# A decoder layer on one core: zero products in TensorE's waits, a second bank for the projection, late residuals on ScalarE and GpSimd, product tiles of two rounds

## The chip, the core and the metric

The kernel runs on one core of a Trainium2 chip. The time is that of the device for one execution, in microseconds (us). The kernel before takes 216.85 us, the median of three runs (216.04 to 216.9). Its profile was taken from one more execution.

## What is computed

One decoder layer over 8 sequences of 128 positions and 256 channels, in three parts with a residual sum and a layer norm each: attention with 16 query and 4 key heads, a long convolution gated by a second input, and a feed-forward net whose inputs are quantised to 8 bits in groups of 64.

```python
x = x + attn(layernorm(x), Wq, Wk, Wv, Wo)
x = x + xattn(layernorm(x), k, skip, ctx, ctx, 8)
x = x + ffn(layernorm(x), w1, w2, w3)
# xattn: kv = v[:, :, :, None] * ctx[:, :, None]; y = causal_conv(kv, k) + skip * kv
#        out = sum over i of y[i, j] * ctx[i]
# ffn:   h = silu(q(x) @ s(w1).T) * (q(x) @ s(w2).T); out = q(h) @ s(w3).T
# q: round to 8 bits by the largest of a group of 64; s: sign times mean magnitude
```

## The kernel before

Each engine runs its own list of instructions in the order in which it is written (one function per engine: sync, tensor, scalar, vector, gpsimd); semaphores alone tie them together. A sequence is one tile of 128 partitions by 256 channels. A loop over steps `s` pipelines the sequences, and in one step different engines hold different ones.

**Attention**, steps `s` = 1 to 7. TensorE computes the scores of sequence `s` in two halves (`scores`, lines 364 and 366), VectorE takes their row maxima (`maxima`, L939, and two small instructions L949 and L951), TensorE turns these (`t_m`) and computes the transposed scores (`scores_t`), ScalarE the exponentials (`exps`, L715), TensorE the products with the values (`values`, L401), and two steps later the transposition of the attention output (`t_a`), the projection (`project`, L429) and VectorE's residual sum (`residual2`, L969). Meanwhile the queries and keys of sequences two and three ahead are made: ScalarE's scaled copy of the QKV product (`e_qkv`, `raw`), the rotary sum (`terms` on GpSimd, `rope` on VectorE), and the split of each number into three bf16 parts (`hi_parts` and `mids` on ScalarE, `rests` and `lows` on VectorE, L913, L920 and L922). From sequence 2 on a DMA on SP's queue transposes the parts (L275). `pacc`, one PSUM bank, holds the value products, the transposed attention output and the projection in turn; `values(b)` waits for `residual2(b-1)` for that reason. The bank `pproj` holds most QKV products up to step 2 and the convolution's transposed output later.

**Convolution**, 32 rounds of 8 channel groups. GpSimd multiplies pairs of channels into one of four slots of `kv` (`products`, L1311), TensorE multiplies with a Toeplitz tile that a DMA brings (`conv`, L450 to L452, into one of four `ring` banks), VectorE gates two rounds at a time and sums them (`gate_and_sum`, L1002 and L1005). GpSimd also makes the skip terms between the products (`skip_sum`, `skip_share`). The first half's results are transposed in round 20 and 21 (`t_o`, L526) and added by `residual3` (L1074, with the statistics L1077), the second half's in the first feed-forward step.

**Feed-forward**, a sequence per step. TensorE: `t_xq`, `less_xhi`, `up` twice (L573), then `t_h` (L591), `less_hhi`, `down`, `down_low`. VectorE: `hidden` (L1128), `scales_h`, `dequant_h` (L1163), and for a pair of sequences `scales_x` and `dequant_x` (L1091 to L1110). ScalarE: `silu`, the casts, `round_h` (L808), `norm3`. GpSimd: `scale_h` (L1393), `relative_h`.

`keep_warm(bank, n)` issues n products of a tile of zeros with itself, 128x512, into a bank whose content isn't read. Before the change it is called once, at the start, with 12.

## Time and profile before

| | |
|---|---|
| median of three runs | 216.85 us |
| the profiled execution, its time | 216.29 us |
| the profiled execution, its span | 214.5 us |
| TensorE busy | 189.2 us (88%) |
| VectorE busy | 168.9 us (79%) |
| ScalarE busy | 105.5 us (49%) |
| GpSimd busy | 96.3 us (45%) |
| attention, second step to the first round | 26.5 to 93 us |
| convolution | 93 to 149 us |
| feed-forward | 149 us to the end |

The span is from the first to the last instruction of the profile; the time is that of the device, a little more. A busy share says little here, since each engine waits at other places; what ended a wait stands in brackets behind an instruction, and where the engine named had long been done, it was another.

### The profile page before, as it was taken

What the parts mean: (1) busy time and instruction counts of PE and PEld (TensorE: products, weight loads), DVE (VectorE), ACT (ScalarE), POOL (GpSimd) and SP (SyncE); (2) the same over time, 40 slices, a digit from 0 to 9 for tenths busy, and PEclk for the clock granted to TensorE, in tenths of its full rate; (3) what the DMA queues carried; (4) which work ended last, traced back from release to release, by engine and by line L of the source; (5) the groups of instructions that cost most, each with busy time, mean ns of one, the idle gap of its engine ahead of it and who ended that gap; (6) DMA issues with size and microseconds to landing.
All of it is one profiled execution on the core that took longest, in us unless ns stands there. A gap on an engine that the chain in (4) does not pass through costs nothing.

```text
span 214.5 us, 3626 instructions
## 1 busy us (share of the span) xinstructions
PE 189.2 (88%) x1228; PEld 120.7 (56%) x1234; DVE 168.9 (79%) x320; ACT 105.5 (49%) x205; POOL 96.3 (45%) x148
## 2 busy tenths in 40 slices
PE   7788679899889997899998999967877899999994
PEld 2445334455444653476876888854534556666662
DVE  0667881948988768748798999998898899786993
ACT  2378446568567543531129800305154797557551
POOL 5278140303462325464799998920323625332000
PEclk9999955999999999999999999999999999999999
DMA  6999550623606540001232332200000000000002
GB/s 198 344 414 387 164 108 17 122 53 72 108 19 122 28 97 0 5 24 49 73 94 75 100 103 66 85 23 0 0 0 3 3 24 28 23 1 24 28 0 73
DMA packets 25937, 16.95 MB, mean 79 GB/s; under 512 B 16448, under 2 KB 24768, under 8 KB 25920
## 3 DMA queue, kind: packets, MB, share of 16 engines
q1 hardware_dynamic: 25776, 16.19, 27.7%
q10 hardware_dynamic: 144, 0.53, 0.7%
q8 instruction: 10, 0.16, 0.3%
q14 instruction: 7, 0.06, 0.1%
HBM read 11.74 MB, written 1.05 MB: 60 GB/s over the span
## 4 chain that ended last, share of the span: by engine, by line
PE 39%; DVE 34%; issue 13%; POOL 6%; ACT 3%; DMA 2%; SPq 0%; DVEq 0%; POOLq 0%; ACTq 0%
DVE z L1002 4%; PE ring L573 4%; DVE oT L1005 4%; PE ring L450 4%; PE ring L452 3%; PE ring L451 3%; PE pacc L401 3%; DVE nmax L939 3%; DVE ham L1115 3%; DVE pT L1128 2%; PE pacc L429 2%; DMA xs<-x 2%; POOL rot_b L1274 2%; DVE kv L1163 2%; PE ring L364 2%
## 5 line engine op out<-in xcount | busy, mean ns | idle before, releaser
L1311 POOL TENSOR_TENSOR kv<-vT,cT 128x512 f32<-128x512 f32 x32 | 33.6, 1066 | 3.3 <-PE ring L452 3.3
L1393 POOL TENSOR_TENSOR hv<-pT,hrc 128x1024 f32<-128x1024 f32 x6 | 11.4, 1902 | 35.4 <-DVE htop L1137 35.4
L939 DVE TENSOR_REDUCE nmax<-ring 128x8 f32<-128x1024 f32 x16 | 19.5, 1220 | 5.0 <-PE ring L366 5.0
L450 PE MATMUL ring<-kv,toep 128*128 128x256 f32 x64 | 19.9, 393 | 2.7 <-DVE z L1002 1.8
L1002 DVE TENSOR_TENSOR z<-ring,cT 128x1024 f32<-128x1024 f32 (+1 forms) x17 | 19.6, 1151 | 1.0 <-PE ring L452 1.0
L1005 DVE TENSOR_REDUCE oT<-z 128x128 f32<-128x1024 f32 (+1 forms) x17 | 19.7, 1157 | 0.6
L451 PE MATMUL ring<-kv,toep 128*128 128x256 f32 x64 | 19.0, 379 | 0.0
L452 PE MATMUL ring<-kv,toep 128*128 128x256 f32 x64 | 19.0, 379 | 0.0
L715 ACT ACTIVATE pT<-ring 128x1024 f32<-128x1024 f32 x16 | 16.4, 1025 | 4.3 <-PE ring L388 4.3
L1300 POOL TENSOR_TENSOR rs<-ve,half_neg 128x1 f32<-128x1 f32 x8 | 4.9, 617 | 24.0 <-DVE ve L978 24.0
L1128 DVE SCALAR_TENSOR_TENSOR pT<-ring,sw,pT 128x1024 f32<-128x1024 f32 x8 | 10.2, 1280 | 6.1 <-PE ring L573 4.7
L450 PEld LDWEIGHTS ring<-kv,toep 128*128 128x128 f32 x64 | 10.7, 189 | 6.9 <-issue 5.9
L800 ACT ACTIVATE pT<-ring,sw 128x1024 f32<-128x1024 f32 x7 | 7.8, 1116 | 12.1 <-PE ring L573 12.1
L364 PE MATMUL ring<-mask_bf,ident_bf 128*128 128x512 bf16 x32 | 12.7, 398 | 0.6 <-ACT pT L715 0.6
L452 PEld LDWEIGHTS ring<-kv,toep 128*128 128x128 f32 x64 | 12.2, 190 | 1.7
L451 PEld LDWEIGHTS ring<-kv,toep 128*128 128x128 f32 x64 | 12.2, 190 | 1.6
L722 ACT COPY pv<-pacc 128x512 f32<-128x512 f32 x8 | 4.7, 585 | 13.7 <-PE pacc L401 13.7
L1293 POOL TENSOR_TENSOR skc<-skc,vT 128x256 f32<-128x256 f32 x8 | 5.9, 736 | 10.8 <-ACT vT L733 10.2
L831 ACT ACTIVATE w1f<-xs,nb,rs 128x256 f32<-128x256 f32 x8 | 4.3, 599 | 13.0 <-POOL nb L1378 13.0
L1274 POOL TENSOR_TENSOR rot_b<-raw,tab 128x160 f32<-128x160 f32 x16 | 10.2, 656 | 1.0 <-ACT raw L663 1.0
L707 ACT COPY nmT<-pt 128x128 bf16<-128x128 bf16 x16 | 4.2, 265 | 12.9 <-PE pt L374 12.9
L315 PE MATMUL pq_pproj<-wqkv_s,kv 128*128 128x384 f32 x20 | 8.9, 574 | 1.8 <-DVE wqkv_s L888 1.1
(184 smaller groups left out, 476.2 us busy)
## 6 DMA issues: line engine op xcount, KB each, us to landing
toep<-filt SPq DMA_DIRECT2D x32, 128.0 KB, 2.0
cT<-ctx_g SPq DMA_DIRECT2D x2, 512.0 KB, 7.9
w1f<-w1t SPq DMA_DIRECT2D x1, 1024.0 KB, 10.2
w2f<-w2t SPq DMA_DIRECT2D x1, 1024.0 KB, 12.3
w3f<-w3t SPq DMA_DIRECT2D x1, 1024.0 KB, 14.8
out<-res SPq DMA_DIRECT2D x8, 128.0 KB, 1.7
tab<-table ACTq DMA_DIRECT2D x1, 522.0 KB, 4.4
kv<-x_t SPq DMA_DIRECT2D x2, 256.0 KB, 5.4
```

What stands on the lines that cost most here:

```text
L364: mm(bank, ident_bf[:, :], repeat(mask_bf), start=True, stop=False)
L450: mm(ring[:, slot, C:2 * C], toep[:, t % U, P:C], kvs[:, 0, :], start=True, stop=False)
L451: mm(ring[:, slot, C:2 * C], toep[:, t % U, 0:P], kvs[:, 1, :], start=False, stop=True)
L452: mm(ring[:, slot, 0:C], toep[:, t % U, 0:P], kvs[:, 0, :], start=True, stop=True)\
L715: nc.scalar.activation(pT[:, u, 8 * r:8 * r + 8, :].rearrange("p h t -> p (h t)"), src, ACT.Exp)\
L939: V.tensor_reduce(nmax[:, u, heads], ring[:, 2 * r:2 * r + 2, :].rearrange("p g (i k) -> p (g i) k", i=GRP), AX.X, ALU.max, negate=True).t ...
L1002: tt(zt, y, ci, ALU.mult).then_inc(sem("z_ready"), 1)
L1005: V.tensor_reduce(oT[:, half, :, chans].rearrange("p m (r j) -> p r m j", r=rounds), zt.rearrange("p (r m) j i -> p r m j i", r=rounds), A ...
L1128: V.scalar_tensor_tensor(hid[:, u, :], ring[:, 0:2, :].rearrange("p g t -> p (g t)"), sw[:, 1:2], gate[:, u, :], ALU.mult, ALU.mult).then_ ...
L1274: Q.tensor_tensor(ov[:, :, s, :], rv[:, :, 1 - s, :], tv[:, :, s, :], ALU.mult)\
L1311: Q.tensor_tensor(kv[:, t % NSLOT, :, :, :], vi, cj, ALU.mult).then_inc(sem("kv_ready"), 1)
L1393: Q.tensor_tensor(split(hv[:, u, :], NF), split(hid[:, u, :], NF), over(hrc[:, u, :], QG), ALU.mult)\
```

## The change

TensorE gets fifteen zero products more, in groups of 2 to 4, between the QKV products and the second attention step, and a wait for the fifth scaled QKV tile ahead of three of these groups. From sequence 1 on, the transposed attention output and the projection go to `pproj` instead of `pacc` (`out_bank`); `values` waits for the copy of the value products out of `pacc` instead of the residual sum, and `t_a` for the residual sum before it. On VectorE, `rope(3)`, two statistics and their moments go behind the first row maxima of step 1, `lows` behind the second row maxima of each step, `gate_and_sum(0)` ahead of the next to last residual sum, and the last normalisation of the attention output ahead of `norm2`. On ScalarE `mids(2)` goes ahead of the first exponential. GpSimd computes the product tiles of two rounds in one instruction; `conv` waits for the pair, and the pair for both rounds that used its slots. The residual sums of the last four sequences leave VectorE: ScalarE copies the two banks into SBUF (`e_out`, into `res` and `vn`, which are free then), GpSimd adds them (`late_residual`), VectorE keeps the statistics (`late_stats`), behind the next scales. TensorE's first feed-forward step is written out, with `t_xq(1)` ahead of the four `t_o`.

The diff, cut to its lines (the other products are paired in the same way):

```diff
         res = sb("res", [P, 2, C])
+        late = (res[:, :, :].rearrange("p u c -> p (u c)"), vn[:, :, :].rearrange("p u c -> p (u c)"))
...
             return pacc if b in (1, 3, 5) else pproj
+        def out_bank(b):
+            return pproj if b else pacc
...
             def values(b):
                 pe.wait_ge(sem("vaug_ready"), b + 1)
-                if b >= 1:
-                    pe.wait_ge(sem("x2_ready"), b)
+                if b == 0:
+                    pe.wait_ge(sem("raw_ready"), 6)
+                elif b == 1:
+                    pe.wait_ge(sem("x2_ready"), 1)
                 else:
-                    pe.wait_ge(sem("raw_ready"), 6)
+                    pe.wait_ge(sem("pv_ready"), b)
...
             def t_a(b):
                 pe.wait_ge(sem("at_ready"), b + 1)
+                if b == 1:
+                    pe.wait_ge(sem("raw_ready"), B)
+                elif b:
+                    pe.wait_ge(sem("x2_ready"), b)
                 for k in range(CK):
-                    last = tr(pacc[:, k * P:(k + 1) * P], at[:, u, k * P:(k + 1) * P], ident)
+                    last = tr(out_bank(b)[:, k * P:(k + 1) * P], at[:, u, k * P:(k + 1) * P], ident)
...
                 for k in range(CK):
-                    last = mm(pacc[:, 0:C], atT[:, u, k, :], wo_s[:, k, :], start=(k == 0), stop=(k == CK - 1))
+                    last = mm(out_bank(b)[:, 0:C], atT[:, u, k, :], wo_s[:, k, :], start=(k == 0), stop=(k == CK - 1))
...
             def conv(t):
                 pe.wait_ge(sem(f"toep_in{t % U}"), (t // U) * 16 + 16)
-                pe.wait_ge(sem("kv_ready"), t + 1)
+                pe.wait_ge(sem("kv_ready"), t // 2 + 1)
...
             qkv(3)
+            keep_warm(ring[:, 3, :], 3)
             qkv(4)
+            keep_warm(ring[:, 3, :], 2)
...
             t_k(0)
+            keep_warm(ring[:, 3, :], 2)
...
             t_k(1)
+            pe.wait_ge(sem("raw_ready"), 5)
+            keep_warm(pproj, 2)
             t_m(0, 0)
+            keep_warm(pproj, 2)
...
             t_q(1, 1)
+            keep_warm(pproj, 4)
...
             def t_o(b):
...
                 if b < HB:
-                    pe.wait_ge(sem("at_ready"), B)
+                    pe.wait_ge(sem("x2_ready"), B)
...
                 else:
-                    pe.wait_ge(sem("x3_ready"), B // 2)
+                    pe.wait_ge(sem("late_ready"), 2)
...
             pe.wait_ge(sem("sw_ready"), 2)
-            for s in range(B + 2):
+            up(0, 0)
+            up(0, 1)
+            t_xq(1)
+            t_o(HB)
+            t_o(HB + 1)
+            less_xhi(1)
+            t_o(HB + 2)
+            t_o(HB + 3)
+            for s in range(1, B + 2):
...
                 at_step(up, s, 1)
-                if s == 0:
-                    for b in range(HB, B):
-                        t_o(b)
...
             def e_a(b):
...
                     act.wait_ge(sem("proj_ps"), b - 1)
-                copy(atT[:, u, :, :].rearrange("p k t -> p (k t)"), pacc[:, 0:C]).then_inc(sem("atT_ready"), 1)
+                copy(atT[:, u, :, :].rearrange("p k t -> p (k t)"), out_bank(b)[:, 0:C]).then_inc(sem("atT_ready"), 1)
...
             e_m(0, 0)
+            mids(2)
...
             e_qkv(5)
-            mids(2)
...
+            def e_out(pair):
+                act.wait_ge(sem("conv_ps"), 2 * (pair + 1))
+                copy(late[pair - 2], pair_bank(pair)).then_inc(sem("late_ready"), 1)
...
             low_x(0)
-            for s in range(B + 2):
+            silu(0)
+            e_xq(1)
+            e_out(2)
+            low_x(1)
+            e_out(3)
+            for s in range(1, B + 2):
...
             def residual2(b):
                 wait("proj_ps", b + 1)
-                tt(xs[:, b, :], pacc[:, 0:C], xs[:, b, :], ALU.add).then_inc(sem("x2_ready"), 1)
+                tt(xs[:, b, :], out_bank(b)[:, 0:C], xs[:, b, :], ALU.add).then_inc(sem("x2_ready"), 1)
...
             maxima(0, 1)
+            lows(2)
             e_q(1, 1)
-            lows(2)
-            rope(3)
-            stats1_of(6, 7)
-            moments1(4)
...
                 maxima(s, 0)
+                if s == 1:
+                    rope(3)
+                    stats1_of(6, 7)
+                    moments1(4)
...
                 at_step(norm2, s - 3)
-                at_step(lows, s + 2)
...
                 maxima(s, 1)
+                at_step(lows, s + 2)
...
             skip_sums(0)
+            gate_and_sum(0)
...
             moments2(B - 2)
-            gate_and_sum(0)
+            normalise(B - 1)
             norm2(B - 2)
-            normalise(B - 1)
...
                 ts(sw[:, 2:3], pacc[:, 2:3], 2.0 ** -H_LIFT, None, ALU.mult).then_inc(sem("sw_ready"), 1)
+            def late_stats():
+                for b in range(HB, B):
+                    if b % 2 == 0:
+                        wait("x3_ready", b // 2 + 1)
+                    V.bn_stats(st3[:, b, :], xs[:, b, :]).then_inc(sem("st3_ready"), 1)
...
                 at_step(hidden, s)
-                if s == 1:
-                    residual3(3)
...
                     dequant_x(1)
-                    residual3(2)
                 if s == 1:
+                    late_stats()
...
             def products(t):
-                shape = [P, CK * HB, NI, NI]
+                slot, g = t % NSLOT, slice(t % G, t % G + 2)
+                shape = [P, 2 * CK * HB, NI, NI]
...
                 if t >= NSLOT:
-                    gp.wait_ge(sem("conv_done"), t - NSLOT + 1)
-                vi = vT[:, t // G, t % G, :, :].rearrange("p m (o i) -> p m o i", o=1).broadcast_to(shape)
-                cj = cT[:, t // G, t % G, :, :].rearrange("p m (j o) -> p m j o", o=1).broadcast_to(shape)
-                Q.tensor_tensor(kv[:, t % NSLOT, :, :, :], vi, cj, ALU.mult).then_inc(sem("kv_ready"), 1)
+                    gp.wait_ge(sem("conv_done"), t - NSLOT + 2)
+                vi = vT[:, t // G, g, :, :].rearrange("p g m (o i) -> p (g m) o i", o=1).broadcast_to(shape)
+                cj = cT[:, t // G, g, :, :].rearrange("p g m (j o) -> p (g m) j o", o=1).broadcast_to(shape)
+                Q.tensor_tensor(kv[:, slot:slot + 2, :, :, :].rearrange("p s m j i -> p (s m) j i"), vi, cj, ALU.mult)\
+                    .then_inc(sem("kv_ready"), 1)
...
                     products(0)
-                    products(1)
...
             products(2)
-            products(3)
...
             gp.wait_ge(sem("eps_ready"), 3)
-            for t in range(14, ROUNDS):
+            for t in range(14, ROUNDS, 2):
                 products(t)
-                if t % 2 and t < 26:
-                    skip_share((t - 15) // 2 + 2)
+                if t < 26:
+                    skip_share((t - 14) // 2 + 2)
...
+            def late_residual(pair):
+                gp.wait_ge(sem("late_ready"), pair - 1)
+                both = xs[:, 2 * pair:2 * pair + 2, :].rearrange("p b c -> p (b c)")
+                Q.tensor_tensor(both, late[pair - 2], both, ALU.add).then_inc(sem("x3_ready"), 1)
...
                     out_scale(s)
+                if s == 0:
+                    late_residual(2)
+                    late_residual(3)
```

TensorE, from the sixth QKV product to the second step's first scores: `qk` parts are turned, `blank` is the tile of zeros. Before:

```order
L329 MATMUL pq_pproj<-ident_bf,qk 103x128 x8
L336 MATMUL pt<-ident_bf,qk 103x128 x4
L374 MATMUL pt<-ident_bf,nm_parts 128x128
L383 MATMUL ring<-qkT 128x512 x2
L345 MATMUL ring<-ident_bf,mask_bf 64x4x64 x4
L388 MATMUL ring<-nmT,sel_bf 128x128 x8
L329 MATMUL pq_pproj<-ident_bf,qk 103x128 x8
```

and now:

```order
L333 MATMUL pq_pproj<-ident_bf,qk 103x128 x8
L340 MATMUL pt<-ident_bf,qk 103x128 x4
L467 MATMUL pq_pproj<-blank 128x512 x2
L378 MATMUL pt<-ident_bf,nm_parts 128x128
L467 MATMUL pq_pproj<-blank 128x512 x2
L387 MATMUL ring<-qkT 128x512 x2
L349 MATMUL ring<-ident_bf,mask_bf 64x4x64 x4
L392 MATMUL ring<-nmT,sel_bf 128x128 x8
L333 MATMUL pq_pproj<-ident_bf,qk 103x128 x8
L467 MATMUL pq_pproj<-blank 128x512 x4
```

Eight of the zero products stand in this stretch, the last four right ahead of the second step's first scores.

VectorE, from the second pair's `xv` (scaled x) on: `xs` holds the residual stream, `pT` the hidden tile, `hi` and `kv` its rounded and dequantised form. Before:

```order
L1099 TENSOR_TENSOR xv<-w1f,xrc 128x512
L1110 SCALAR_TENSOR_TENSOR w2f<-xv,xsc_up 128x512
L1074 TENSOR_TENSOR xs<-pq_pproj,xs 128x512
L1077 BN_STATS st<-xs 128x6 x2
L1128 SCALAR_TENSOR_TENSOR pT<-ring,sw,pT 128x1024
L1074 TENSOR_TENSOR xs<-pq_pproj,xs 128x512
L1077 BN_STATS st<-xs 128x6 x2
L1163 SCALAR_TENSOR_TENSOR kv<-hi,hrel 128x1024
```

and now:

```order
L1137 TENSOR_TENSOR xv<-w1f,xrc 128x512
L1148 SCALAR_TENSOR_TENSOR w2f<-xv,xsc_up 128x512
L1166 SCALAR_TENSOR_TENSOR pT<-ring,sw,pT 128x1024
L1201 SCALAR_TENSOR_TENSOR kv<-hi,hrel 128x1024
L1153 TENSOR_REDUCE ham<-pT 128x16
L1156 TENSOR_SCALAR hsc<-ham 128x16
L1158 RECIPROCAL hrc<-hsc 128x16
L1175 TENSOR_REDUCE htop<-hsc 128x1
L1177 TENSOR_REDUCE hinv<-hrc 128x1
L1107 BN_STATS st<-xs 128x6 x4
```

Both residual sums and the four statistics have left the place between the x scales and the dequantised tile; the statistics now come behind the next scales.

GpSimd, in rounds 4 to 9: `kv` are the product tiles, `rs` the second layer norm's factor, `skc` the skip terms. Before:

```order
L1311 TENSOR_TENSOR kv<-vT,cT 128x512 x2
L1300 TENSOR_TENSOR rs<-ve,half_neg 128x1
L1311 TENSOR_TENSOR kv<-vT,cT 128x512 x2
L1288 TENSOR_TENSOR skc<-cT,skip_b 128x2x128
L1293 TENSOR_TENSOR skc<-skc,vT 128x2x128
L1317 TENSOR_TENSOR skc<-cT,wsk 128x8x32
L1311 TENSOR_TENSOR kv<-vT,cT 128x512
L1300 TENSOR_TENSOR rs<-ve,half_neg 128x1
L1311 TENSOR_TENSOR kv<-vT,cT 128x512
```

and now:

```order
L1348 TENSOR_TENSOR kv<-vT,cT 128x1024
L1336 TENSOR_TENSOR rs<-ve,half_neg 128x1
L1348 TENSOR_TENSOR kv<-vT,cT 128x1024
L1324 TENSOR_TENSOR skc<-cT,skip_b 128x2x128
L1329 TENSOR_TENSOR skc<-skc,vT 128x2x128
L1355 TENSOR_TENSOR skc<-cT,wsk 128x8x32
L1348 TENSOR_TENSOR kv<-vT,cT 128x1024
L1336 TENSOR_TENSOR rs<-ve,half_neg 128x1
```

Each pair of product instructions is one of twice the size, and the factor of the last sequence now comes behind both rounds of a pair.

## Rows read from the trace of the kernel before

**Rows 1.** The page: granted TensorE clock in tenths, forty slices of the span.

```profile
PEclk9999955999999999999999999999999999999999
```

**Rows 2.** Busy time by stretch: us, busy and count by engine, granted clock, DMA.

```profile
23.10:26.50 3.40, 2.07 (x23) 1.08 (x23) 2.60 (x5) 1.64 (x4) 0.00 (x0) 1.00 0.29 90
26.50:36.80 10.30, 9.16 (x45) 4.00 (x46) 5.15 (x15) 5.25 (x16) 2.98 (x5) 0.50 0.35 65
...
26.54:38.65 12.11, 11.00 (x63) 4.66 (x63) 6.00 (x16) 6.14 (x16) 2.98 (x5) 0.58 0.36 68
38.65:47.70 9.05, 8.50 (x76) 4.62 (x73) 5.95 (x14) 5.78 (x14) 2.00 (x4) 1.00 0.39 74
...
65.18:73.26 8.08, 7.64 (x72) 4.24 (x70) 6.66 (x16) 5.57 (x15) 2.14 (x3) 1.00 0.49 85
```

**Rows 3.** Instructions in order of time, TensorE: start, us, line, output<-inputs, [idle before<-releaser].

```profile
1.19 5.15 PE L457 MATMUL ring<-blank 128*128 128x512 bf16 x12 [1.19 <-DVE blank L1009]
...
10.12 1.45 PE L315 MATMUL pacc<-wqkv_s,kv 128*128 128x384 f32 x4
...
26.54 0.59 PE L364 MATMUL ring<-mask_bf,ident_bf 128*128 128x512 bf16 x1 [0.63 <-ACT pT L715]
...
31.84 2.88 PE L315 MATMUL pq_pproj<-wqkv_s,kv 128*128 128x384 f32 x4
```

**Rows 4.** The same view, VectorE and ScalarE, second attention step.

```profile
28.43 0.75 DVE L876 BATCH_NORM_STATS2 st<-xs 128x6 f32<-128x256 f32 x2
...
29.50 1.22 DVE L939 TENSOR_REDUCE nmax<-ring 128x8 f32<-128x1024 f32 x1
...
32.24 1.03 ACT L715 ACTIVATE pT<-ring 128x1024 f32<-128x1024 f32 x1
```

**Rows 5.** The same view, TensorE and VectorE, around the value products.

```profile
55.20 1.07 PE L401 MATMUL pacc<-pT,vaug 128*32 128x512 f32 x8 [0.55 <-POOL vaug L1258]
...
45.09 0.43 DVE L920 TENSOR_TENSOR qk<-rest,qk 128x256 bf16<-128x256 f32 x1 [2.18 <-ACT qk L692]
...
54.69 0.41 DVE L969 TENSOR_TENSOR xs<-pacc,xs 128x256 f32<-128x256 f32 x1
...
57.56 1.22 DVE L939 TENSOR_REDUCE nmax<-ring 128x8 f32<-128x1024 f32 x1 [0.42 <-PE ring L366]
```

**Rows 6.** The same view, GpSimd and VectorE, last attention step.

```profile
82.83 2.09 POOL L1311 TENSOR_TENSOR kv<-vT,cT 128x512 f32<-128x512 f32 x2
...
83.95 0.98 DVE L951 TENSOR_TENSOR nm_parts<-nmax,nm_parts 128x8 bf16<-128x8 f32 x1
...
86.97 1.15 DVE L985 TENSOR_SCALAR vn<-xs,mv,rs 128x256 f32<-128x256 f32 x1 [0.66 <-POOL rs L1300]
```

**Rows 7.** The page's groups: GpSimd's large products (busy, mean ns | idle before).

```profile
L1311 POOL TENSOR_TENSOR kv<-vT,cT 128x512 f32<-128x512 f32 x32 | 33.6, 1066 | 3.3 <-PE ring L452 3.3
L1393 POOL TENSOR_TENSOR hv<-pT,hrc 128x1024 f32<-128x1024 f32 x6 | 11.4, 1902 | 35.4 <-DVE htop L1137 35.4
```

**Rows 8.** Instructions in order of time, convolution rounds, TensorE and VectorE.

```profile
115.00 0.67 PE L450 MATMUL ring<-kv,toep 128*128 128x256 f32 x2 [0.63 <-issue]
...
96.93 0.42 DVE L969 TENSOR_TENSOR xs<-pacc,xs 128x256 f32<-128x256 f32 x1 [2.69 <-PE pacc L429]
...
117.86 1.23 DVE L1002 TENSOR_TENSOR z<-ring,cT 128x1024 f32<-128x1024 f32 x1 [0.98 <-PE ring L452]
```

**Rows 9.** The same view, first feed-forward steps, VectorE, ScalarE and TensorE.

```profile
157.35 0.68 DVE L1074 TENSOR_TENSOR xs<-pq_pproj,xs 128x512 f32<-128x512 f32 x1
...
161.31 1.21 DVE L1163 SCALAR_TENSOR_TENSOR kv<-hi,hrel 128x1024 f32<-128x1024 int8 x1
...
158.98 1.05 ACT L808 CAST hi<-hv 128x1024 int8<-128x1024 f32 x1
...
162.57 1.09 PE L591 MATMUL pq_pproj<-tab,kv 128*128 128x128 f32 x8 [1.53 <-DVE kv L1163]
```

**Rows 10.** The page's groups: a ScalarE copy of 128x512 out of PSUM.

```profile
L722 ACT COPY pv<-pacc 128x512 f32<-128x512 f32 x8 | 4.7, 585 | 13.7 <-PE pacc L401 13.7
```

5 lines of the change are left out of this document (removed).

## The prediction

> **What bounds the kernel now.** I read the page's slices first: the reader is to see that the granted TensorE clock stands at a half in two of the forty slices and at full in all others [rows 1]. Then the busy times by stretch: in 26.50 to 36.80 us the granted clock is 0.50, the 1.2 GHz level, and TensorE is busy 9.16 of 10.30 us; in the 3.40 us ahead of it TensorE was busy 2.07 us only, at full clock [rows 2]. So the fall followed a thin stretch, and in what came after it TensorE was the bound. Then the instructions in order of time, per engine, for three places: the attention steps (one per sequence, 8 to 9 us), the convolution rounds, the first feed-forward steps. In the attention steps at full clock TensorE is busy 7.64 of 8.08 us [rows 2]; it is the bound, with short waits for VectorE. In the convolution the bound passes from GpSimd (TensorE idles 0.63 us ahead of a round, VectorE 0.98 us ahead of the next gating) to VectorE from 117.86 us on [rows 8]. In the feed-forward start VectorE sets the pace, and TensorE waits 1.53 us for it [rows 9].
>
> **The change part by part.** The sum is made against the profiled execution: span 214.5 us, time 216.29 us, so 1.79 us lie around the span. The median of the runs is 216.85 us, 0.56 above it.
>
> **Zero products and the order of the second step.** Fifteen products of 128x512 are put into TensorE's waits between 14 and 27 us. One costs 0.43 us at the lower level (twelve took 5.15 us) [rows 3], so about 0.22 us at full clock: 3.2 us of work, nearly all in waits that are there anyway. The last four (0.87 us) stand in the 0.63 us wait ahead of the second step's scores [rows 3], so about 0.2 us sticks out. The wait that comes with them, for the fifth scaled QKV tile, was met long before. In the thin stretch of 3.40 us nearly five of the fifteen fall, about 1.0 us, which takes TensorE from 2.07 to about 3.1 us busy there. That idle zeros count as work is seen at the start, where twelve of them are all that TensorE did: the QKV products after them run at full speed (a tile's four passes in 1.45 us, where the tile in the slow stretch took 2.88 us) [rows 3]. I take it that the clock holds.
>
> At full clock the step now taking 12.11 us (26.54 to 38.65) comes under what its neighbours show: 8.08 us where VectorE has least to do, 9.05 us for the next one, which also carries a QKV product [rows 2]. That is a gain of 3.1 to 4.0 us. I take 8.4 us, nearer the lower end: in this step the change also moves a rotary sum and the last statistics behind the row maxima. Today the statistics (0.75 us, and small pieces) run from 28.43 us and the maxima of 1.22 us start behind them at 29.50 us, a good 1.0 us after they could [rows 4]. What is late next is ScalarE: the split of that rotary sum stands ahead of the second exponential on its queue, so the exponential, today at 32.24 us [rows 4], comes earlier by about 1 us only and not by 2. Gain 12.11 - 8.4 = 3.7 us.
>
> **Bank change, and the low parts after the maxima.** The value products of two steps wait 0.55 us each; the page of the trace names GpSimd, but what ended it is the residual sum at 54.69 + 0.41 us [rows 5]. With the projection in another bank this wait goes, at most 2 x 0.55 = 1.1 us. Against it, the subtraction of the low parts (0.43 us and a small one after it, together 0.6 us) [rows 5] now stands between two row maxima. VectorE had 0.42 us to spare there [rows 5], so up to four steps can lose 0.2 us and one, which had no such wait, 0.4 us. The DMA transpose starts later by as much, but its tile is needed more than a step after. I take 0, between -0.5 and +1.1 us. In the last step the value products no longer wait for a residual sum either; that is before a stretch bound by GpSimd and VectorE, where it is lost: 0.
>
> **Product tiles of two rounds.** Sixteen instructions of 128x1024 replace 32 of 1.066 us. The nearest row is another 128x1024 product on GpSimd, 1.902 us [rows 7]; the other end is twice the old one, 2.13 us. I take 1.90: 16 x 0.23 = 3.7 us less GpSimd work, which is on the path only where GpSimd leads, in rounds 10 to 20, and no more of it than the waits of 0.63 and 0.98 us there [rows 8]: at best +0.9 us. The price: a round can't start on half a pair, and a product waits until both rounds of the old pair are done. Worse, VectorE instructions of some kinds stand still while GpSimd's runs. A subtraction of 8 elements a partition took 0.98 us and ended with the second product of a pair, at 82.83 + 2.09 us; the normalisation at 86.97 us took 1.15 us [rows 6]. A waiting VectorE instruction gets in between two products; with one instruction of 1.90 us it waits up to 0.84 us longer. At the two places shown this costs some 0.25 us of path in the last attention step. In the rounds I expect one such wait, at the last normalisation, which eats the +0.9. I take -0.2 us for this part, between -1.7 and +0.9.
>
> The Trainium skill, SBUF — State Buffer, § Who interferes with whom, states that whichever of VectorE (two SBUF inputs or a two-port mode) and GpSimd issues first holds their shared ports for the whole instruction. The two VectorE rows agree with that; it speaks against longer instructions. The GPSIMD Engine Reference, § Elementwise — side-by-side cycle accounting, gives about 2.6 cycles of 1.2 GHz an element for two inputs; by that, an estimate, the pair takes 2.2 us and the sum would be near 213; the row of 1.90 us is the one I use.
>
> **Sums ahead of residuals.** The first gating goes into 2.69 us in which VectorE waits today [rows 8]; what it displaces has slack: 0.
>
> **Late residuals.** Two residual sums (0.68 us each) [rows 9] and four statistics (0.75 us a pair) [rows 4] stand on VectorE between the scaling of the second pair and the first dequantised hidden tile, which starts at 161.31 us and for which TensorE waits 1.53 us [rows 9]. 2 x (0.68 + 0.75) = 2.9 us leave that place; 1.5 us of it (the statistics) comes back behind the next scales. ScalarE gets two copies of 128x512 (0.585 us) [rows 10] and GpSimd two sums of 128x512 (1.07 us each by the nearest row) [rows 7], both in waits of theirs. Not all of it counts: the dequantised tile also needs ScalarE's rounding, which runs 158.98 + 1.05 = 160.03 us [rows 9] behind work that the change leaves where it is. So VectorE can start at 160.1 instead of 161.31 us: 1.2 us, and the later steps follow this one. The bound below is 0.1 us, if GpSimd's 1.07 us gets in ahead of the dequantisation of the second x pair and holds it; above, 1.4.
>
> **Sum.** 3.7 + 0 - 0.2 + 0 + 1.2 = 4.7 us. From the profiled execution 211.6 us, from the median 212.15; I say 212.0 us.
>
> **The rivals.** (1) The clock falls all the same, in that stretch or one later. For it: the added work leaves gaps, and the clock at 0.50 outlasted several fairly busy stretches; against it: the gaps shrink to a third. Then the reordering alone gives about 1.2 us of the 3.7, and the time is 212.0 + 2.5 = 214.5 us. (2) The residual sums on GpSimd hold up VectorE and the double products cost their worst: 1.1 + 1.5 us are lost, 214.6 us; the rows speak against both at once, since VectorE's request stands first in the order of today. One of the two alone gives 213.1 to 213.5. (3) Slower: VectorE standing behind the double products all through. By the code nine VectorE instructions from the last attention step to the end of the rounds are of the kinds that waited (four small ones behind the last two row maxima, the last three normalisations, two at the first x scales); if each stood 0.84 us longer and on the path, that is 7.6 us, and the time is 212.0 + 7.4 = 219.4 us. It decides the sign from seven of the nine on; the trace shows a wait of this size at few places, and in the rounds VectorE's large instructions, which don't wait, come between. The rule of SBUF — State Buffer in the Trainium skill would give just this if GpSimd always issued first. (4) The pair granularity doesn't do what it says: the instruction takes 2.13 us and GpSimd leads for longer; about 0.7 us lost, 212.7.
>
> **How the numbers follow.** A change of 0.5% is 1.1 us, about what a measurement of this kernel can tell from none. Forecast (with rival 4 in its range, 210.3 to 213.0): 0.66. Rival 1: 0.15, of which a fifth ends within 0.5% of before. Rival 2: 0.13, of which a fifth likewise. Rival 3: 0.06, nearly all slower. So faster 0.87, same 0.08, slower 0.05. The range takes in the bounds (the favourable ends of the attention and feed-forward terms take 2.0 us off) and rivals 1 and 2 up to their middle: 210.0 to 214.8 us.
>
> **What would show it.** Granted clock 1.00 over 26 to 37 us and the second step near 8.4 us; if it reads 0.5 anywhere there, the first term is wrong. The gating that today starts at 117.86 us some 3.5 us earlier. GpSimd's pair at 1.90 us. TensorE's 1.53 us wait ahead of the first hidden transposition shorter by 1.2 us or so. VectorE's small casts and normalisations over 1.2 us in the rounds would speak for rival 3. A QKV-to-convolution stretch that is no shorter than before would make the whole prediction wrong.

## The result, and the profile after

The changed kernel took 215.99 us (median of 20 runs, 213.18 to 218.34). Run beside it, the kernel before took 216.44 us (20 runs, 215.37 to 217.09). The ratio of the comparison is 0.993, with a 95% interval of 0.990 to 0.996: a gain of 0.4 to 1.0%, where 2.2% was forecast. The forecast was wrong; the time lies above its range. The profiled execution of the changed kernel took 218.06 us, its span is 216.2 us. The ratio leaves out the executions that took over 1.5% more than the fastest: of the changed kernel eight of 20, with mean clocks of 0.968 to 0.976, the profiled one among them, and the median of the other twelve is 215.17 us. The profile is used here for where things stand and how long each takes; what it costs at full clock is read from other runs.

The page shows first where the clock stands. This is the granted TensorE clock in forty slices, as in [rows 1]:

```profile
PEclk9999999999997998599999999999999999999999
```

The half-speed slices at 26 to 37 us are gone, and two new dips stand later. Busy times by stretch (us; busy and count by engine; granted clock; DMA), to be read beside [rows 2]:

```profile
26.81:34.75 7.94, 7.15 (x64) 3.16 (x62) 4.49 (x12) 5.06 (x13) 2.90 (x5) 1.00 0.44 85
...
62.00:67.00 5.00, 3.87 (x43) 1.99 (x40) 4.44 (x12) 3.50 (x10) 1.43 (x3) 1.00 0.68 131
67.00:71.00 4.00, 4.00 (x22) 2.41 (x22) 1.69 (x3) 1.47 (x4) 0.71 (x2) 0.57 0.02 4
...
82.50:84.50 2.00, 0.63 (x9) 0.36 (x4) 1.93 (x5) 0.62 (x2) 0.83 (x1) 0.97 0.00 0
84.50:91.50 7.00, 7.00 (x38) 3.35 (x36) 3.77 (x6) 1.86 (x3) 2.46 (x2) 0.52 0.00 1
```

The second step takes 7.94 us at full clock, where it took 12.11. But the clock now falls towards its lower level of 1.2 GHz twice (granted clock 0.57 and 0.52 over the two stretches), behind stretches in which TensorE was busy 3.87 of 5.00 us and 0.63 of 2.00 us. In each stretch after a fall TensorE has no gap at all: it is the bound.

To cut the kernel into stages I use five events that both programs have: the second row maxima of the first sequence, the first ones of the third and of the eighth, the first convolution round, and the first hidden product. Instructions in order of time (start, us, engine, line), VectorE and TensorE, the kernel before:

```profile
23.59 1.22 DVE L939 TENSOR_REDUCE nmax<-ring 128x8 f32<-128x1024 f32 x1
39.81 1.22 DVE L939 TENSOR_REDUCE nmax<-ring 128x8 f32<-128x1024 f32 x1
82.43 1.22 DVE L939 TENSOR_REDUCE nmax<-ring 128x8 f32<-128x1024 f32 x1 [0.61 <-PE ring L366]
92.95 0.48 PE L450 MATMUL ring<-kv,toep 128*128 128x256 f32 x1
150.70 1.28 DVE L1128 SCALAR_TENSOR_TENSOR pT<-ring,sw,pT 128x1024 f32<-128x1024 f32 x1 [1.22 <-PE ring L573]
```

And the changed kernel:

```profile
23.80 1.21 DVE L970 TENSOR_REDUCE nmax<-ring 128x8 f32<-128x1024 f32 x1
36.27 1.22 DVE L970 TENSOR_REDUCE nmax<-ring 128x8 f32<-128x1024 f32 x1
80.99 1.22 DVE L970 TENSOR_REDUCE nmax<-ring 128x8 f32<-128x1024 f32 x1 [0.62 <-PE ring L370]
94.72 0.48 PE L460 MATMUL ring<-kv,toep 128*128 128x256 f32 x1
152.29 1.28 DVE L1166 SCALAR_TENSOR_TENSOR pT<-ring,sw,pT 128x1024 f32<-128x1024 f32 x1 [1.23 <-PE ring L590]
```

| stage, us | before | after | after, no fall in the stage |
|---|---|---|---|
| to the second step's end | 39.81 | 36.27 | |
| of it, from the first sequence's second maxima | 16.22 | 12.47 | 12.47 |
| third to seventh step | 42.62 | 44.72 | 43.14 (run with single products) |
| last step | 10.52 | 13.73 | 10.58 (run with lows back) |
| rounds, to the first hidden product | 57.75 | 57.57 | 57.57 |
| feed-forward part, to the end of the span | 63.8 | 63.9 | 63.9 |

The last column takes two values from experiments told below. The same events there, first with single products (36.06 and 79.20 us), then with lows back:

```profile
36.06 1.22 DVE L970 TENSOR_REDUCE nmax<-ring 128x8 f32<-128x1024 f32 x1
79.20 1.23 DVE L970 TENSOR_REDUCE nmax<-ring 128x8 f32<-128x1024 f32 x1 [0.62 <-PE ring L370]
...
35.64 1.22 DVE L970 TENSOR_REDUCE nmax<-ring 128x8 f32<-128x1024 f32 x1
77.83 1.23 DVE L970 TENSOR_REDUCE nmax<-ring 128x8 f32<-128x1024 f32 x1 [0.62 <-PE ring L370]
88.41 0.48 PE L460 MATMUL ring<-kv,toep 128*128 128x256 f32 x1
```

The first gain of 3.75 us came. The two falls give back 1.6 and 3.2 us (fourth column against third), the third to seventh step are 0.5 us longer even at full clock, and the feed-forward part gained nothing.

### The profile page after: what moved, and what is told of

Its sections match the earlier page's. It is cut to its first block, busy times and chain, and to the rows that moved or that the text cites. A ratio compares the mean times of both kernels' runs of the same rounds, so it can differ in the third digit from the quotient of the medians.

```text
span 216.2 us, 3641 instructions
## 1 busy us (share of the span) xinstructions
PE 193.5 (89%) x1249; PEld 122.4 (57%) x1249; DVE 168.4 (78%) x318; ACT 106.7 (49%) x207; POOL 96.7 (45%) x134
## 4 chain that ended last, share of the span: by engine, by line
PE 47%; DVE 36%; POOL 6%; issue 5%; ACT 3%; DVEq 0%; POOLq 0%
DVE nmax L970 6%; DVE z L1033 4%; PE ring L590 4%; DVE oT L1036 4%; PE pq_pproj L439 4%; PE ring L370 3%; PE ring L368 3%; PE ring L467 3%; POOL kv L1348 3%; DVE ham L1153 3%; PE pq_pproj L319 3%; PE ring L460 3%; DVE kv L1201 2%; PE ring L387 2%; PE pacc L407 2%
## 5 line engine op out<-in xcount | busy, mean ns | idle before, releaser
L1348 POOL TENSOR_TENSOR kv<-vT,cT 128x1024 f32<-128x1024 f32 x16 | 31.2, 1952 | 5.9 <-PE ring L462 5.8
L368 PE MATMUL ring<-mask_bf,ident_bf 128*128 128x512 bf16 x32 | 13.2, 413 | 0.0
L1201 DVE SCALAR_TENSOR_TENSOR kv<-hi,hrel 128x1024 f32<-128x1024 int8 (+1 forms) x9 | 9.8, 1100 | 1.6 <-ACT hi L830 1.4
L1286 POOL TENSOR_TENSOR rs<-ve,half_neg 128x2 f32<-128x2 f32 (+1 forms) x5 | 3.6, 726 | 15.6 <-DVE ve L915 9.9
L370 PEld LDWEIGHTS ring<-qkT 103*128 103x128 bf16 x96 | 7.8, 102 | 3.9 <-issue 0.8
```

Source lines behind the costliest of these rows:

```text
L368: mm(bank, ident_bf[:, :], repeat(mask_bf), start=True, stop=False)
L370: last = mm(bank[:, i * P:(i + 1) * P], qT(b)[0:STK, g * GRP + i, :], kT(b)[0:STK, g, :], start=False, stop=(i == GRP - 1))
L1201: V.scalar_tensor_tensor(split(hq[:, u, cols], NF // pieces), split(hi8[:, u, cols], NF // pieces), -QB, over(hrel[:, u, groups], QG), ALU ...
L1348: Q.tensor_tensor(kv[:, slot:slot + 2, :, :, :].rearrange("p s m j i -> p (s m) j i"), vi, cj, ALU.mult)\
```

## Experiments

Fourteen kernels. Each time is a median over its runs; the kernel before took 216.3 to 216.9 us beside them. In 85 executions of it there, its mean clock was never over 0.992, so each of them had a fall somewhere. The start, up to the first sequence's second row maxima, takes 23.16 to 24.10 us in the profiles of the ten kernels that share it, so single executions are compared by their stages.

**The low parts.** VectorE ahead of the sixth step's first maxima (63.23 us), changed kernel, in order of time:

```profile
60.27 1.23 DVE L970 TENSOR_REDUCE nmax<-ring 128x8 f32<-128x1024 f32 x1 [0.46 <-PE ring L370]
...
61.82 0.42 DVE L951 TENSOR_TENSOR qk<-rest,qk 128x256 bf16<-128x256 f32 x1
62.16 0.22 DVE L953 TENSOR_TENSOR qk<-rest,qk 128x64 bf16<-128x64 f32 x1
62.29 1.02 DVE L939 TENSOR_TENSOR rot<-rot_a,rot_b 128x320 f32<-128x320 f32 x1
63.23 1.21 DVE L970 TENSOR_REDUCE nmax<-ring 128x8 f32<-128x1024 f32 x1
```

Now VectorE idles 0.46 us ahead of the second maxima, and has no slack ahead of the next ones, where the low parts stand and the rotary sum takes 1.02 us (0.49 elsewhere) beside GpSimd's skip product (62.24 us, 0.73 us long). TensorE waits 0.74 us for the parts of the maxima. The edit that puts them back:

```
                 at_step(norm2, s - 3)
+                if s >= 2:
+                    at_step(lows, s + 2)
                 at_step(residual2, s - 2)
                 maxima(s, 1)
-                at_step(lows, s + 2)
+                if s == 1:
+                    lows(3)
```

> The changed kernel with the subtractions of the low parts back ahead of the residual sum and of the second row maxima, in the steps from the third on. Theory 1 (moving them made the row maxima of the next step late, TensorE waits 0.74 us in one piece for them, and behind that thin stretch the clock falls): the waits of 0.46, 0.74 and 0.74 us ahead of the transposed maxima in steps 3 to 5 go to under 0.2 us, the fall at 67 to 71 us is absent, and the time is some 2 us lower than the changed kernel, near 214. The fall in the last step stays, since the wait of 0.98 us there has another cause (the small casts behind GpSimd's double product). Theory 2 (the bank change makes that wait, by taking away the one ahead of the value products): the waits stay over 0.4 us, the fall too, and the time stays within 0.7 us of the changed kernel. Theory 3 (the falls come without regard to these waits): the fall is anywhere, the median moves by less than 0.7 us.

Measured 214.23 us (six runs; the steps 3 to 5 of the expectation count from 0). The same events stand at 35.64 and 77.83 us: third to seventh step 42.19 us, 0.95 less than the 43.14 of the changed kernel at full clock. So the moved low parts did cost that, but not as theory 1 had it: the wait stayed at 0.74 us in one step (55.15 us), where the rotary sum still takes 1.06 us, and went to 0.17 in the next (63.35 us), and at the same mean clock the runs are lower by 0.9 us (0.984) to 1.3 us (0.991), not by 2. The fall did not leave, it came elsewhere. Stretches of this run in the feed-forward part:

```profile
152.00:154.00 2.00, 0.14 (x1) 0.15 (x2) 1.97 (x2) 0.00 (x0) 2.00 (x3) 1.00 0.00 0
154.00:159.00 5.00, 4.07 (x14) 1.65 (x14) 3.52 (x4) 1.76 (x4) 0.93 (x1) 0.66 0.01 3
```

**Zero products in the later steps** of the changed kernel:

```
+                if s >= 2:
+                    keep_warm(pacc[:, :], 4 if s == B - 1 else 3)
                 t_m(s, 0)
                 at_step(qkv, s + 5)
+                if s >= 3:
+                    keep_warm(pacc[:, :], 1)
                 at_step(t_a, s - 2)
```

> The changed kernel with further zero products in a free bank: three of them ahead of the transposed maxima in each step from the third on, four in the last, and one ahead of the transposition of the attention output from the fourth step on, 0.86 to 1.08 us of work in waits of 0.86 to 1.38 us. Theory 1 (the falls of the clock follow these waits, and they are all that was lost): granted clock 1.00 in all executions over 40 to 95 us, the first convolution round at 94.7 - 5.1 = 89.6 us, time 211 to 211.5 us, and less spread among the runs. Theory 2 (the later steps are longer for another reason, such as VectorE behind GpSimd's double product): the clock may hold, but the first convolution round stays at 92 us or later and the time over 214 us. If zeros delay the work behind them, up to 0.3 us a step, 213 us.

Measured 214.58 us (six runs). The profiled execution has full clock through all the attention, and its first round at 89.64 us, as expected; then the clock falls behind 154 us, as above. Only one of six had a mean clock of 1.00: 213.21 us. That is the changed kernel at full clock, with the further zeros in it; its stages without a fall add up to the same (211.4 us of span, 213.2 us).

**Late residuals.** GpSimd and VectorE of the changed kernel, in order of time:

```profile
158.29 1.25 POOL L1447 TENSOR_TENSOR xs<-res,xs 128x512 f32<-128x512 f32 x1
159.51 1.72 POOL L1447 TENSOR_TENSOR xs<-vn,xs 128x512 f32<-128x512 f32 x1
...
158.32 1.77 DVE L1148 SCALAR_TENSOR_TENSOR w2f<-xv,xsc_up 128x512 f32<-128x512 int8 x1
...
160.15 0.44 PE L560 MATMUL pt<-tab,w2f 128*128 128x128 f32 x2 [2.23 <-DVE w2f L1148]
```

The dequantisation of the second x pair stands behind GpSimd's first sum: 1.77 us in place of 0.69. TensorE waits 2.23 us for it, and ScalarE's rounding of the first hidden tile, which is queued behind the x tile's copies, starts 9.35 us after the first hidden product (161.64 - 152.29), where it was 8.28 us (158.98 in [rows 9]). The edit, ahead of the two sums:

```
+                    gp.wait_ge(sem("hq_ready"), 1)
                     late_residual(2)
```

> The changed kernel, with GpSimd's two late residual sums waiting until the first dequantised hidden tile is written. Theory 1 (the first of the two runs from 158.29 us while the dequantisation of the second x pair waits to start, which takes 1.77 us in place of 0.69, and ScalarE's rounding of the first hidden tile stands behind it): that dequantisation takes 0.7 us, the first hidden transposition comes 9.9 us after the first hidden product in place of 11.7, and the time is 1.1 to 1.8 us below that of the changed kernel at the same clock. Theory 2 (the place is bound by ScalarE's rounding or the x transposition in any case): the gain is under 0.4 us.

Measured 216.07 us (12 runs; ratio 0.984 to 0.990). The median is no lower than that of the changed kernel: all runs of both had falls, and half of what the place gains is lost again. By stage: the dequantisation takes 0.69 us, as theory 1 has it, the first hidden transposition comes 10.64 us after the first hidden product (159.19 - 148.55; 11.71 in the changed kernel, 11.87 before). But the sums now run until 161.7 us, where GpSimd's second hidden scaling could start at 160.8 us: 63.35 us from the first hidden product to the end, 63.9 in the changed kernel.

**Zero products alone**, put into the kernel before (the fifteen of the change, with the wait):

```
             t_k(1)
+            pe.wait_ge(sem("raw_ready"), 5)
+            keep_warm(pproj, 2)
             t_m(0, 0)
+            keep_warm(pproj, 2)
             scores_t(0, 0)
             t_q(1, 1)
+            keep_warm(pproj, 4)
...
```

> The kernel before with the fifteen zero products and the wait ahead of them alone; no other part of the change. Theory 1 (the zeros hold the clock in the second step, and the order of before leaves no such wait in steps 3 to 6): granted clock 1.00 over 26 to 37 us, the second step 9.4 to 10.9 us long in place of 12.1 (the order adds the rest), no fall in steps 3 to 6, one possible in the last step, whose wait of 0.92 us is there already; time 213.5 to 215 us, below the kernel before by 1.5 to 3. Theory 2 (a clock held in one place falls in a later one, whatever the order): a fall at 45 to 92 us in most executions, time within 1 us of the kernel before.

Measured 215.89 us (12 runs; ratio 0.996 to 1.001): theory 2. Clock 1.00 at 26 to 37 us in the profiled execution, and a fall at 84 to 89 us, behind the waits of the last step. Where the falls of its other executions lie (mean clock 0.984 or 0.992) no trace shows.

**Without the zero products**: the same lines taken out of the changed kernel, all else stays.

> The changed kernel without its fifteen zero products; all else stays. Theory 1 (the zeros held the clock in the second step; the order alone shortens it by about 1.2 us): a fall behind 24 to 28 us in most executions, the second step 10 to 11.5 us long, mean clock 0.96 to 0.98, time 216.5 to 219. Theory 2 (the order alone fills the thin stretch enough): granted clock 1.00 over 26 to 37 us, the second step 7.7 to 8.2 us, time as the changed kernel within 0.5 us.

Measured 216.90 us (12 runs), 0.9 us over the changed kernel. The profiled execution, by stretch:

```profile
24.00:27.00 3.00, 2.07 (x23) 1.07 (x23) 2.67 (x7) 2.17 (x6) 0.00 (x0) 1.00 0.04 7
27.07:35.02 7.95, 7.16 (x62) 3.17 (x63) 4.57 (x12) 5.16 (x13) 2.90 (x5) 1.00 0.44 85
58.00:62.00 4.00, 4.00 (x26) 2.51 (x22) 1.49 (x3) 1.97 (x5) 3.23 (x6) 0.57 0.45 102
68.00:72.00 4.00, 4.00 (x24) 2.54 (x23) 1.75 (x4) 2.38 (x6) 1.42 (x2) 0.57 0.21 40
```

Neither theory as it was put. The thin stretch ahead of 27 us is there, TensorE busy 2.07 us of 3.40 (23.67 to 27.07) as in [rows 2], and this time no fall follows; falls follow at 58, 68 and 160 us. So the same thin stretch need not be followed by a fall. Across its runs the kernel stood lower in its mean clock (0.967 to 0.984) than with the zeros (0.968 to 0.991).

**The bank change undone:**

```
-            return pproj if b else pacc
+            return pacc
...
-                elif b == 1:
-                    pe.wait_ge(sem("x2_ready"), 1)
                 else:
-                    pe.wait_ge(sem("pv_ready"), b)
+                    pe.wait_ge(sem("x2_ready"), b)
...
```

> The changed kernel with the attention output's transposition and projection back in the bank of the value products, and so with the value products' wait for the residual sum; the low parts stay where the change put them. Theory 1 (the late low parts make the row maxima late): the steps that were 8.77 us long at full clock get longer by what the bank change saved, 0.3 us in each of two to four steps, the time is 0.5 to 1.2 us above the changed kernel at the same mean clock. Theory 2 (the bank change turns two short waits into one long one, and that is where the clock falls): the wait ahead of the transposed maxima goes from 0.74 to under 0.3 us in steps 3 to 5, the value products wait 0.5 us again, and fewer runs show a fall: the median is 1 us or more below the changed kernel.

Measured 218.39 us (ten runs), 2.4 us over the changed kernel (0.7 to 3.4 us at a like mean clock). More than expected, and not where it was: the third and fourth step take 9.42 and 8.79 us, as in the changed kernel (9.41 and 8.78), but the rounds 59.50 us (93.15 to 152.65) in place of 57.57. With VectorE's new order the last value products wait 1.87 us for a residual sum that now stands behind the first gating (96.27 us). VectorE's sum and TensorE's products:

```profile
98.66 0.41 DVE L994 TENSOR_TENSOR xs<-pacc,xs 128x256 f32<-128x256 f32 x1
...
99.18 1.06 PE L405 MATMUL pacc<-pT,vaug 128*32 128x512 f32 x8 [1.87 <-issue]
```

**Single products**, 32 instructions of 128x512, issued two in a row:

```
-                shape = [P, 2 * CK * HB, NI, NI]
+                shape = [P, CK * HB, NI, NI]
...
             products(8)
+            products(9)
             rsqrt2(B - 1)
...
```

> The changed kernel with one product instruction for each round (128x512) as before. Theory 1 (the double products are not what loses the time): the last attention step is 0.1 to 0.2 us shorter at full clock, the convolution rounds to the first hidden product take 57.6 to 57.8 us as in both kernels, and the time is within 0.5 us of the changed kernel at the same mean clock. Theory 2 (they hold up VectorE in the last step and so bring the fall at 84 to 91 us): the wait of 0.98 us ahead of the transposed maxima in the last step goes to 0.5 us or less, there is no fall there in any execution, and the median is 1.5 us or more lower.

Measured 213.60 us (six runs). The last step is 0.06 us shorter, and its wait 0.92 us: the double products did not make that one. But the rounds take 56.28 us (89.72 to 146.00) in place of 57.57, which neither theory had. So VectorE's order of before was put back in it:

```
-            gate_and_sum(0)
             residual2(B - 2)
             moments2(B - 2)
-            normalise(B - 1)
+            gate_and_sum(0)
             norm2(B - 2)
+            normalise(B - 1)
```

> The changed kernel with single products and with the residual sum, its statistics and the last normalisations around the first gating in the order of before. With single products the stretch from the first convolution round to the first hidden product was 56.28 us, before it was 57.75. Theory 1 (the new order of sums ahead of residuals, priced at nothing in the forecast, is what gained this): the stretch goes back to 57.3 to 57.8 us. Theory 2 (the bank change gained it, through the value products of the last sequence, which no longer wait for a residual sum): it stays at 56.2 to 56.6 us.

Measured 215.05 us (four runs, too few for a verdict on the time), rounds 56.28 us (94.17 to 150.45): VectorE's order gained nothing, and the bank change was left, or GpSimd's order. Each was put alone into the kernel before:

```
             products(8)
-            rsqrt2(B - 1)
             products(9)
+            rsqrt2(B - 1)
```

> The kernel before with one swap on GpSimd: the tenth product ahead of the last reciprocal root in place of behind it. Theory 1 (that root waits 0.93 us for VectorE's statistics, the tenth product behind it starts at 107.56 us where its slot was free at about 106.1, and from there on GpSimd leads the rounds): the stretch from the first convolution round to the first hidden product goes from 57.75 to 56.3 us, the time 1.3 to 1.5 us below the kernel before at the same clock. Theory 2 (the bank change gained it): the stretch stays at 57.4 to 57.8 us.

The other has `out_bank` and its waits as in the change, and nothing else:

> The kernel before with the bank change alone, with its waits: transposition and projection of the attention output in the other bank. Theory 1 (GpSimd's order is what counts in the convolution): the stretch from the first convolution round to the first hidden product stays at 57.3 to 57.8 us. In the attention steps the waits of 0.55 us ahead of two value products go, and with VectorE's old order the two long ones shorten by 0.3 us each: third to eighth step 0.5 to 0.9 us shorter at full clock. Theory 2 (the bank change gained the 1.47 us): the stretch goes to 56.3 us.

Measured 215.72 and 215.31 us (ten runs each), rounds 57.36 and 57.34 us: each has 0.4 of the 1.47 us. The eighth gating (117.86 us in [rows 8], 24.91 us after the first round) and a small instruction of the x scales settle it. VectorE with the swap:

```profile
116.76 1.21 DVE L1002 TENSOR_TENSOR z<-ring,cT 128x1024 f32<-128x1024 f32 x1
...
138.90 0.87 DVE L1097 TENSOR_SCALAR xsc_up<-xsc 128x8 f32<-128x8 f32 x1
```

With single products:

```profile
113.83 1.22 DVE L1033 TENSOR_TENSOR z<-ring,cT 128x1024 f32<-128x1024 f32 x1
...
135.96 0.12 DVE L1135 TENSOR_SCALAR xsc_up<-xsc 128x8 f32<-128x8 f32 x1
```

From the first round to that gating: 24.91 us before, 24.52 with the swap (92.24 to 116.76), 24.50 with the bank change (92.00 to 116.50), 24.11 with both and single products (89.72 to 113.83). So 0.4 us each, and they add. From there to the first hidden product: 32.84 us with the swap, 32.17 with single products. The 0.67 us are about what the small instruction has, 0.87 less 0.12: with the swap it stands beside the last of GpSimd's products (to 139.74 us), with single products behind it. That is the luck of what it meets; no term of the forecast had it. With double products the gating comes at 24.98 us (119.70 - 94.72): 0.87 us later than with single ones. The changed kernel, GpSimd and VectorE:

```profile
103.25 1.95 POOL L1348 TENSOR_TENSOR kv<-vT,cT 128x1024 f32<-128x1024 f32 x1 [1.11 <-PE ring L462]
...
141.39 0.70 DVE L1132 TENSOR_SCALAR xsc<-xam 128x8 f32<-128x8 f32 x1
```

The pair waits 1.11 us for TensorE; the single products at that place (97.11 us) don't wait. And one of the small instructions of the x scales takes 0.70 us beside the last pair, 0.29 with single products, so that the rest of the rounds takes 32.59 us in place of 32.17.

The bank change alone has one thing more to show. The rotary sum and GpSimd's skip product in its fourth and fifth step:

```profile
56.13 0.49 DVE L917 TENSOR_TENSOR rot<-rot_a,rot_b 128x320 f32<-128x320 f32 x1
56.13 1.08 POOL L1302 TENSOR_TENSOR skc<-skc,vT 128x256 f32<-128x256 f32 x1 [1.09 <-ACT vT L742]
...
64.33 1.07 DVE L917 TENSOR_TENSOR rot<-rot_a,rot_b 128x320 f32<-128x320 f32 x1
64.32 0.73 POOL L1302 TENSOR_TENSOR skc<-skc,vT 128x256 f32<-128x256 f32 x1 [1.09 <-ACT vT L742]
```

Before, the rotary sum was over when the skip product began (56.65 and 57.26 us). Without the waits of 0.55 us the two meet. In the fourth step GpSimd's takes 1.08 us in place of 0.73, which costs nothing, and the step is 0.50 us shorter (8.20); in the fifth VectorE's takes 1.07 us in place of 0.49, and the step is no shorter (8.78 us, 8.71 before).

**The two repairs together**, the low parts back as above, and the sums at another place:

```
+                    gp.wait_ge(sem("xq_ready"), 2)
                     late_residual(2)
```

> The changed kernel with two repairs: the low parts ahead of the second row maxima from the third step on (as in the run with that alone), and GpSimd's late residual sums waiting until the second x pair is dequantised, which puts them into 155 to 158 us of GpSimd's idle time and into no VectorE instruction of two SBUF inputs. Expected by the rows of the two runs with one repair each: conversion of the gain of 1.3 us of the first (at the same mean clock) and 1.0 to 1.9 us of the second, first hidden product to the end 62.0 to 62.6 us in place of 63.9, span 208 to 209 us with a clock of 0.99, time about 210 to 212 at the median. Rival (what the late residuals free is taken up by the next rounding on ScalarE, as in the run with the other wait): first hidden product to the end 63.3 us or more, time 213 or more at the median.

Measured 210.86 us (six runs, 210.33 to 214.46; ratio 0.974, 0.971 to 0.978), with a fall in the feed-forward part of the profiled execution (63.1 us from the first hidden product to the end, 0.5 over what was expected). The sums now lie where GpSimd idles:

```profile
152.78 1.27 POOL L1450 TENSOR_TENSOR xs<-res,xs 128x512 f32<-128x512 f32 x1 [0.76 <-DVE w2f L1151]
154.01 1.27 POOL L1450 TENSOR_TENSOR xs<-vn,xs 128x512 f32<-128x512 f32 x1
```

**Zero products in the waits that remain**, the main lines:

```
+                keep_warm(pacc[:, :], (0, 0, 4, 0, 3, 0, 0, 4)[s])
                 t_m(s, 0)
...
+            keep_warm(duo[:, 0, :], 3)
             t_m(B - 1, 1)
...
+                if s == 1:
+                    keep_warm(pacc[:, :], 5)
                 at_step(t_xq, s + 1)
```

> The same two repairs, and zero products in the waits that remain: ahead of the transposed maxima in steps 3, 5 and 8 of the attention (four, three, four), ahead of the last transposed maxima (three), one ahead of each transposition of the attention output from step 4 on, and nine around the third x transposition of the feed-forward part. If the falls of the clock follow TensorE's thin stretches and nothing else: granted clock 1.00 in most executions, span about 207.5 to 208.5, time 209.5 to 210.5, and the spread of the runs under 1 us. If a fall comes in every execution wherever there is a wait left (the rival that half the earlier runs would bear out): clock 0.98 to 0.99 in most executions, and a median no lower than that of the kernel with the two repairs alone.

Measured 210.62 us (six runs; ratio 0.972, 0.970 to 0.975), all at a mean clock of 0.998 or more. Five of them lie within 210.34 to 210.79. The sixth, the profiled one (211.91 us), had a long start: 24.10 us, 23.16 in the profile of the repairs alone. The median is hardly lower than with the repairs alone, but the runs of 212.6 and 214.5 are gone. The zeros have a price: the third to seventh step takes 42.77 us, 42.18 with the repairs alone. Then the same with single products, as above:

> The kernel with the two repairs and the zero products in the waits that remain, with one product instruction for each round in place of one for two. Theory 1 (the double products cost 1.3 us in the convolution and 0.2 us in the last attention step, as in the run with single products): first convolution round to first hidden product 56.3 us in place of 57.6, time 209.0 to 209.4 us where the one with double products took 210.6, clock 1.00. Theory 2 (the later stages take the gain back, since the filters' loads and the skip sums set the pace there): time within 0.4 us of 210.6.

Measured 209.24 us (five runs, 209.17 to 209.72; ratio 0.967, 0.964 to 0.970), theory 1, and the best version: some 7 us below both kernels. By stretch:

```profile
50.00:90.00 40.00, 37.69 (x331) 20.37 (x333) 33.16 (x74) 20.61 (x47) 17.39 (x25) 1.00 0.27 51
90.00:146.00 56.00, 52.98 (x264) 42.97 (x263) 50.34 (x67) 19.21 (x25) 40.37 (x48) 1.00 0.22 66
146.00:207.00 61.00, 56.33 (x355) 35.31 (x358) 51.52 (x97) 35.91 (x62) 20.43 (x32) 1.00 0.06 18
```

From the first hidden product to the end it takes 62.6 us (145.33 to 207.9): 1.2 us less than before.

**The kernel before with its waits filled**, beside the fifteen:

```
+                if s == 1:
+                    keep_warm(pproj, 10)
+                else:
+                    keep_warm(pacc[:, :], (0, 0, 2, 0, 0, 0, 0, 4)[s])
                 t_m(s, 0)
...
```

> The kernel before with the fifteen zero products and, in the waits that are left, further ones (ten in the wait of 2.4 us in the second step, four and one in the last, one ahead of each transposition of the attention output, two ahead of two value products, three ahead of the last transposed maxima, six ahead of the first hidden transposition); its order of work stays. If the falls follow the waits, the granted clock is 1.00 in most executions here too, and the time is that of the kernel before at full clock: the run with fifteen zeros took a span of 213.4 to 214.2 us with one fall, which cost about 2 us in attention, so a span near 211.8 and a time of 213.2 to 214. That would leave about 4 us of the 7.3 us between the kernel before and the best version to the order of work and single products. Rival (in this order the clock falls somewhere all the same, since the thin stretch ahead of 24 us is the same): clock 0.99 or lower in most executions, time 215 or more.

Measured 214.56 us (six runs, 214.24 to 215.12), mean clock 1.00 in all six; the time is half a us over what was expected, and as much is the price of the zeros: the third to seventh step takes 43.05 us in place of 42.62. So the falls cost the kernel before some 2 us. The best version lies 5.3 us lower at the same clock. Its own products are single ones too, so that is the worth of the rest of the change with the repairs: 1.4 us in the second step (12.47 us in place of 13.91), 0.3 in the third to seventh, 1.5 in the rounds and 1.2 in the feed-forward part; what is left of it is not placed, as the start varies by as much.

## Why the prediction was wrong, point by point

**Zero products and the second step: the gain was right; the step that failed is "I take it that the clock holds".** The gain up to the third sequence was 3.75 us (forecast 3.7), the second step 7.94 us (forecast 8.4), the clock there 1.00. (The zeros of the start, read in the prediction as at the lower level, take 0.43 us each while the granted clock stands at full in [rows 1]: their length shows the level, that row doesn't.) With zeros alone the 16.22 us go to 13.91 (23.75 to 37.66), with the order alone and no fall to 12.40 (24.13 to 36.53): 2.3 us for the clock and 1.5 for the order (forecast 2.5 and 1.2). That the zeros held the clock in this step is shown for the order of before: it is at full in the two profiles with them and falls in the three without. In the new order it held in the one profile without them too. But the clock did not hold for the kernel: it fell later, in the sixth and the last step of the profile, or in the feed-forward part. This is rival 1, given 0.15 and 214.5 us. What it was argued against with (the gaps of that stretch shrink) says nothing on the gaps elsewhere. At full clock the kernel before takes 214.6 us with its waits filled (214.0 by its stages, 2.3 us off its profile) and the changed one 213.2 (one run); at their medians they take 216.4 and 216.0. So the falls cost the one some 2 us and the other 2.8 (2.0 with the median of the twelve): none of the clock's price was won. The sign named for the whole prediction being wrong came as well, in the profile: the first round stands at 94.72 us, 92.95 before. The rest of the miss lies in the terms below.

**Bank change and low parts: taken as 0, between -0.5 and +1.1; measured -0.5 in steps three to seven, +0.4 in the rounds.** The balance of the two halves was off. Both waits of 0.55 us went, but of the 1.1 us that they could give the bank change alone is worth 0.44 in these steps (42.18 us in place of 42.62): without them the rotary sum meets GpSimd's skip product, and in the fifth step it loses. That meeting was in no term. In the rounds it is worth 0.41 us, where I had put 0 ("before a stretch bound by GpSimd and VectorE, where it is lost"). The moved low parts cost 0.95 us, near the end of what was set (0.2 us in four steps and 0.4 in one, 1.2 us): 0.36 in the third step, where the rotary sum takes its usual 0.48 us, and 0.58 in the fourth, where the sum now stands behind them, begins after the skip product (53.47 us) and takes 1.02 us.

**Double products: taken as -0.2, between -1.7 and +0.9; measured about -0.9.** The pair takes 1.95 us (the page's group: 31.2 us for 16), near the row of 1.90 that was used. The estimate from the Trainium skill, GPSIMD Engine Reference, § Elementwise — side-by-side cycle accounting, was 2.2 us; the measurement lies under it. The 0.1 us or so less a pair counts for little: GpSimd's work waits for both rounds of the old pair, and the eighth gating comes 0.87 us later than with single ones. Put into one instruction, the pair also brought an order, both ahead of the last reciprocal root, and that alone is worth 0.39 us. Rival 3 came at one place on the path, the small instruction of the x scales (0.41 us more). Elsewhere it did not: the small cast of the last step took 1.11 us (82.24 us) and the normalisation 2.03 us (85.58 us), as long as the double product beside them ran, but the last step at full clock is only 0.06 us longer. Rival 4 (2.13 us a pair) did not come either.

**Sums ahead of residuals: 0, right** (56.28 us in either order, with the new bank).

**Late residuals: +1.2 forecast, -0.1 measured.** Here the choice between ends failed. The lower bound was named with its mechanism (GpSimd's sum gets in ahead of the dequantisation of the second x pair and holds it), and exactly that happened: by 0.03 us, 158.29 against 158.32. The trace of before had the rows for it, GpSimd's last instruction of that step and VectorE's dequantisation:

```profile
156.12 0.64 POOL L1406 TENSOR_TENSOR hout<-htop,sw 128x1 f32<-128x1 f32 x1
...
156.74 0.69 DVE L1110 SCALAR_TENSOR_TENSOR w2f<-xv,xsc_up 128x512 f32<-128x512 int8 x1
```

GpSimd comes free at 156.76 us, as VectorE reaches that instruction: a queue's end that should have been set beside it. Rows that lie 0.02 us apart don't tell who is first, though, and rival 2 was set down by "VectorE's request stands first in the order of today". The price of the sum was off as well: 1.25 us, not 1.07. With the sums put behind that dequantisation, the forecast's 1.2 us is there (62.6 in place of 63.8 us). The sign that was named for this step misled: the wait ahead of the first hidden transposition did go from 1.53 to 0.30 us, but ahead of it TensorE now waits 2.23 us for the x tile, 0.24 before. With the double products' 0.9 us this is most of rival 2 (0.13), which had been set against a clock that holds. A side effect was not thought of: the wait of 2.23 us that it makes for TensorE is itself a place behind which the clock fell, at 154 us in two runs above.

In all, from before's span of 214.5 us: -3.75 (second step), +0.5 (third to seventh), +0.1 (last step), -0.2 (rounds), +0.1 (feed-forward), +0.2 (start), and 4.7 us for the two falls: 216.2, the span.
